# Products of the identity placed between the waits of five normalisations and of the delta rule's last steps

## What was changed

The twelve products at the start of a normalisation become eight, then four behind the wait for the statistics' first four steps, four behind each variance, four behind each square root and two behind the scale. That is 22 products in all, and 30 in the normalisation that also writes its rows out. At the end of the delta rule 27 products are added: 16 before the last `y_turn`, with the waits for the squares, their means and their roots between them, three between it and the last `y_out`, and eight after that.

```diff
+def keep_awake(nc, ident, out, n):
+
+    for _ in range(n):
+        nc.tensor.matmul(out, ident[:, :], ident[:, :], start=True, stop=True)
...
-            for _ in range(AWAKE):
-                nc.tensor.matmul(bank[0][:, 0, :], ident[:, :], ident[:, :], start=True, stop=True)
+            keep_awake(nc, ident, bank[0][:, 0, :], 8)
+            pe.wait_ge(step, tiles)
+            keep_awake(nc, ident, bank[0][:, 0, :], 4)
+            for k in range(1 if rows_out is None else 2):
+                pe.wait_ge(var_ready, k + 1)
+                keep_awake(nc, ident, bank[0][:, 0, :], 4)
+                pe.wait_ge(std_ready, k + 1)
+                keep_awake(nc, ident, bank[0][:, 0, :], 4)
+            pe.wait_ge(scale_ready, 1)
+            keep_awake(nc, ident, bank[0][:, 0, :], 2)
             for t in range(tiles):
                 pe.wait_ge(xn_ready, t + 1)
...
             y_out(GROUPS - 1, TPB - 2)
+            for done, n in ((ysq_ready, SLOTS * TPB * GROUPS), (yms_ready, TPB * GROUPS), (yrs_ready, TPB * GROUPS)):
+                keep_awake(nc, ident, bankY[:, 0:P], 4)
+                pe.wait_ge(done, n)
+            keep_awake(nc, ident, bankY[:, 0:P], 4)
             y_turn(GROUPS - 1, TPB - 1)
+            keep_awake(nc, ident, bankY[:, 0:P], 3)
             y_out(GROUPS - 1, TPB - 1)
+            keep_awake(nc, ident, bankY[:, 0:P], 8)
```

## The computation

```python
def _layernorm(x, axis=-1, eps=1e-05):
    m = jnp.mean(x, axis=axis, keepdims=True)
    v = jnp.var(x, axis=axis, keepdims=True)
    return (x - m) / jnp.sqrt(v + eps)
...
            def step(S, inp):
                qt, kt, vt, gt, bt = inp
                S = S * jnp.exp(gt)[..., None]
                err = jnp.einsum('bhk,bhkv->bhv', kt, S)
                delta = bt[..., None] * (vt - err)
                S = S + kt[..., None] * delta[:, :, None, :]
                ot = jnp.einsum('bhk,bhkv->bhv', qt, S)
                return (S, ot)
...
            gate = (hidden_states @ Wg + bg).reshape(B, T, H, DV)
            y = o * jax.nn.silu(gate)
            y = y * jax.lax.rsqrt(jnp.mean(y * y, -1, keepdims=True) + EPS) * norm_w
            return y.reshape(B, T, H * DV) @ Wo
```

## Where the time went without the edit

| | us |
|---|---|
| time, median of 3 runs | 1016.02 |
| lowest and highest | 1015.9, 1024.84 |
| the profiled execution's own time | 1011.7 |
| its span on the slowest core (core 5) | 1009.9 |
| PE busy in that span | 847.3 (84%) |
| DVE busy | 550.0 (54%) |
| products of the identity at L221, busy | 23.0 |

### One profiled run, no edit

The page is one execution under the profiler, slowest core; times in us unless marked ns, Lnnn a source line. Parts: engine busy times, 40 slices in busy tenths (PEclk is TensorE's granted clock), DMA queues, the critical chain, the costliest instruction groups (busy, mean ns, idle before and its releaser), DMA issues. The chain is left out here.

```text
span 1009.9 us, 22945 instructions; the slowest of 8 cores (987.4 to 1009.9 us)
## 1 busy us (share of the span) xinstructions
PE 847.3 (84%) x9259; PEld 619.3 (61%) x9259; DVE 550.0 (54%) x1248; ACT 436.6 (43%) x1194; POOL 386.6 (38%) x343
## 2 busy tenths in 40 slices
PE   5655888978989778897788779568998999997898
PEld 3224776657766567665777645435555666666787
DVE  5856664777747678476753223359874233334311
ACT  2543463654626447365363322228872433333111
POOL 0548650596705877058762010185401000000122
PEclk9797787998879879799788779789998999997999
DMA  4156812068020681306537033134900035000560
GB/s 132 73 148 147 220 32 56 1 182 227 12 76 1 158 217 40 82 1 156 162 126 216 8 99 87 53 94 123 275 12 1 0 84 184 1 1 1 123 211 32
DMA packets 57049, 97.24 MB, mean 96 GB/s; under 512 B 8112, under 2 KB 24272, under 8 KB 56784
## 3 DMA queue, kind: packets, MB, share of 16 engines
q1 hardware_dynamic: 56288, 94.46, 34.2%
q0 software_dynamic: 384, 1.05, 0.3%
q10 hardware_dynamic: 272, 0.26, 0.1%
HBM read 89.58 MB, written 7.62 MB: 96 GB/s over the span
## 5 line engine op out<-in xcount | busy, mean ns | idle before, releaser
L677 POOL TENSOR_TENSOR KQ<-KT,dec 128x512 f32<-128x512 f32 x128 | 180.8, 1445 | 24.7 <-DMA dec<-decay 24.7
L938 PE MATMUL bankP<-XT,W 128*128 128x512 f32 x192 | 100.8, 652 | 19.2 <-DVE VT L1310 9.5
L824 ACT ACTIVATE Qd<-Rc 32x256 f32<-32x256 f32 x160 | 66.0, 412 | 61.8 <-DVE Rc L1453 60.1
L2079 POOL TENSOR_TENSOR e_sg<-e_sg,e_share 128x256 f32<-128x256 f32 x16 | 11.5, 725 | 207.0 <-DMA e_share_rem<-share 178.5
L938 PE MATMUL bankQ<-KQ 128*32 128x32 f32 (+2 forms) x2944 | 56.1, 215 | 34.6 <-issue 21.1
L938 PEld LDWEIGHTS bankQ<-KQ 128*32 128x32 f32 (+1 forms) x2944 | 50.2, 124 | 47.7 <-issue 30.8
L718 POOL TENSOR_TENSOR yrs<-yms,mhalf 128x4 f32<-128x4 f32 x16 | 16.2, 1014 | 155.4 <-DVE yms L1331 155.4
L938 PEld LDWEIGHTS bankP<-XT,W 128*128 128x128 f32 x192 | 35.7, 206 | 56.6 <-issue 28.7
L1380 DVE TENSOR_TENSOR KQ<-QT,dec 128x1024 f32<-128x1024 f32 x28 | 40.8, 1459 | 38.3 <-DMA dec<-decay 37.8
L2716 ACT ACTIVATE c_s<-c_s,c_nmax 128x512 f32<-128x512 f32 x64 | 45.9, 717 | 22.4 <-DVE c_nmax L2794 22.4
L2019 PE MATMUL e_bank_up<-XT_hid,e_gu 128*128 128x256 f32 (+1 forms) x216 | 50.0, 388 | 3.5 <-DVE e_hT L2091 2.8
(11 more groups left out here) (343 smaller groups left out, 2068.8 us busy)
## 6 DMA issues: line engine op xcount, KB each, us to landing
dec<-decay SPq DMA_DIRECT2D x144, 256.0 KB, 5.7
s_all<-in_L_ffn_all SPq DMA_DIRECT2D x9, 768.0 KB, 11.6
e_gu<-in_L_ffn_gate_up SPq DMA_DIRECT2D x9, 736.0 KB, 9.0
l_W<-in_L_ffn_kv_wT SPq DMA_DIRECT2D x8, 512.0 KB, 10.2
e_dn<-in_L_ffn_down SPq DMA_DIRECT2D x9, 384.0 KB, 10.0
decay<-KQ SPq DMA_DIRECT2D x9, 256.0 KB, 2.1
W<-in_L_attn_Wv SPq DMA_DIRECT2D x4, 512.0 KB, 8.2
W<-in_L_attn_Wk SPq DMA_DIRECT2D x4, 512.0 KB, 6.8
```

The costliest lines, as they stand in the source:

```text
L677: last = nc.gpsimd.tensor_tensor(out[:, v], a[:, v], b[:, v], ALU.mult)
L824: last = nc.scalar.activation(Qd[near(j), eight(h), near(j)], Rc[near(j), eight(h), :], ACT.Copy)
L938: return nc.tensor.matmul(out, lhsT, rhs, start=first, stop=last)
```

## On the chip

New time over old: 1.0111, so slower.

The changed kernel took 1029.02 us (median of 6 runs, 1026.08 to 1041.8) against 1017.76 us before (6 runs). The ratio is 1.0111, with a 95% interval of 1.0068 to 1.0154: 11.3 us slower. In the later measurements the kernel before had medians of 1030.55 and 1055.57 us, because some executions were slowed by a lower clock on some cores; so ratios of the others are used, and the one kernel without a ratio is read only on the cores that were not slowed.

A forecast was written before the change was run, and what follows sets the result against it. Each normalisation was taken as a chain over all engines that the next block waits for, with added products delaying the turns. 7 + 2.3 - 4 gave about +5 us: 1021 us, 1010 to 1029 in 8 cases of 10.

The forecast's parts named there:

- first, third and last normalisation: In these three, ten more products at full clock, 2.4 us, stand in front of the turns; all counted, 7 us.
- fourth normalisation: Here eighteen more products fill an idle stretch first, and about 2.3 us remain.
- second normalisation: Here 22 products at full clock, 5.3 us, replace twelve in 5.25 us: no difference.
- end of the delta rule: Clock holds: turn 0.4 us later, output product 1.9 shorter, eight products behind it (1.9, 0.5 hidden) give 1.4 back.
- clock given back in later blocks: After the normalisations, two half-clock stretches of 10 and 6 us could give some 5 and 2.5; 4 us counted.
- delta rule itself: The block before its changed end; the prediction's sum holds no term for it.

## Afterwards

### Why the prediction was wrong

The prediction was 1021 us, 5 us slower than before, with a range up to 1029; measured were 1029.02 us, 11.3 us slower. The direction was right, and so was the mechanism: more products of the identity in front of the turns delay the turns. The sum was too small. Of the 8.0 us between 1021 and 1029.02, 1.7 are the kernel before itself, which took 1017.76 us in the six runs of the comparison and 1016.02 in the three known before; the other 6 are the change.

**The main cause.** The normalisations became longer by the added products, 11.0 us in five (31.9 to 42.8 us, mean of the cores). With the change in the normalisations alone the kernel was 1.57% slower (interval 1.13 to 2.01), with the same waits but only twelve products 0.17% (minus 0.42 to 0.76), and with the products at the end of the delta rule alone it stood at 0.9976 of before (0.9924 to 1.0028). With all the products in one piece, without a wait between them, the normalisations took 41.3 us on four cores that had taken 31.9. TensorE works in order, and the first row is ready about 3 us after a normalisation begins (4.6 us in the fourth). Twelve products fit into this time at 2.4 GHz (2.92 us) but not at 1.2 GHz (5.4 us); 22 fit at neither (5.15 and more). The waits between them don't bind, since each has been met before TensorE reaches it.

The terms, as predicted and as the traces have them (us, mean of eight cores; after minus before):

| term | predicted | measured |
|---|---|---|
| first, third and last normalisation | +7 | +2.5, +2.6, +2.8 = +7.9 |
| fourth normalisation | +2.3 | +2.1 |
| second normalisation | 0 | +1.05 |
| end of the delta rule | 0 | -0.3 |
| clock given back in later blocks | -4 | about -4, see below |
| delta rule itself | not in the sum | +3 between the means of the traces, open |

**The step that failed in the normalisations: that the second would not change, as 22 products at full clock take 5.3 us and the twelve had taken 5.25.** The row with 5.25 us came from core 5, the only core of that trace that entered this block at 1.2 GHz and took 6.9 us. The others took 5.6. This is core 6 of the kernel before, in the same view:

```profile
565.57 2.92 PE L221 MATMUL n_bank<-ident 128*128 128x128 f32 x24 [0.79 <-PEq L342]
...
568.80 1.91 PE L225 MATMUL n_bank<-ident,n_xn 128*128 128x128 f32 x8 [0.31 <-ACT n_xn L213]
```

At full clock the twelve had been hidden, and the 22 are not: 6.8 us on every core after. With 0.9 more than predicted in the first, third and last and 0.2 less in the fourth, this is 1.7 us of the missing 6.

**What came back.** The prediction counted 4 us of regained clock in two stretches at half clock, one of 10 us at the start of the sorted experts and one of 6 us at the start of the latent attention. Nothing certain came back in the first: over all traces with twelve products in a normalisation the sorted experts took 72.1 us, with 22 71.8, and both had 21 to 25 us of it at 1.2 GHz. The low clock only falls elsewhere, as in these windows of core 6 after the change (stretch, length, busy time of PE, its weight loads, DVE, ACT and POOL, then the granted clock and the DMA):

```profile
600.00:610.00 10.00, 10.00 (x34) 5.39 (x34) 4.66 (x23) 4.99 (x10) 1.70 (x2) 0.83 0.03 9
610.00:620.00 10.00, 4.80 (x24) 3.50 (x22) 2.02 (x5) 1.43 (x4) 2.42 (x3) 0.85 0.54 170
```

The last block was shorter instead: 78.5, 80.3, 79.2 and 78.4 us in the four traces with twelve products, 76.4 and 76.9 in the two with 22, with 3.1 to 5.2 us at 1.2 GHz against 1.8. Together with 0.7 in the attention, 0.6 in the latent attention and 0.4 in the sorted experts this makes the 4 us. So the size of this term was right by luck: the two blocks it was counted in gave 1.0 us of it.

**The term that was put at nothing.** The delta rule, over half the time, was taken as fixed. It isn't: 556.1 us in the first trace of the kernel before and 564.0 us in the second. The first trace, whose rows carried the prediction, was the luckier one. The four traces with the old normalisations have a mean of 561.2 us, the two with the new ones 564.5. These 3 us would bring the sum near the measured 11.3 (11.0 - 0.3 - 4 + 3 = 9.7, inside the interval of 7 to 16 us that 0.68% to 1.54% make), but they are smaller than the difference between two executions of one kernel, so whether the change lengthens the delta rule stays open. The length goes together with the granted clock: over 48 core traces (six executions, all but that of the kernel with the products in one piece) the length of the block and the time in it at 1.2 GHz correlate at 0.90, with 0.39 us for each us at the low clock. Which of the two sets the other no run separates.

**How much of the 11.3 us is explained.** The terms are means over the cores, the time is that of the slowest core. The mean span of the eight cores, over the executions that the ratios use, is 1008.9 us for the kernel before (11 executions of the later measurements; its first trace had 999.9), 1016.8 for the changed kernel (5), 1020.2 with the new normalisations alone (4), 1005.8 with the products at the end of the delta rule alone (7) and 1008.8 with the waits and twelve products (7), with standard errors of 0.4 to 1.3. The changed kernel's mean core thus lost 7.9 us, give or take 1, beside a sum of 6.7 without the delta rule's 3 us and 9.7 with them; as those executions of the kernel before were measured at a later time, this doesn't decide between the two sums. What the slowest core lost beyond the 7.9 us stays open.

**The end of the delta rule** went nearly as predicted. Sixteen products in the 3.4 us where TensorE had been idle kept its clock at 2.4 GHz, and the output product fell from 3.55 us (mean of the cores, 3.78 on the slowest) to 1.99; the eight products behind it took 1.3 us of that back, because they end after the last addition and the block ends with them. The turn behind the sixteen came 0.04 us later and not 0.4, since they start before the idle time does. The added products also let the second normalisation begin at full clock: with the new normalisations alone it took 8.1 us, with both parts 6.8.

### What to carry to other kernels

Work that is there only to keep the TensorE clock up must end before the real operand is ready, counted at the clock that the block begins with: here 3 us, or twelve of these products at full clock. A wait that is already met when the engine reaches it doesn't pace anything; filler behind it is simply in front of the real work, and filler behind the last real product delays a block that ends with all its engines. Before one core's row of a short stretch carries a term, look at the same row on the other cores, and take a second trace of a long block before calling its length fixed.

### What the runs showed that was not expected

- Two executions of one kernel differ by 8 us in the mean length of the delta rule over eight cores (556.1 and 564.0), and the cores of one execution by up to 27 us in it (548.3 to 575.5, with the products at the end of the delta rule alone), with the granted clock as the only difference found. The Trainium skill ("TensorE: Matmul & The Clock Gate", Part 1) warns, for the start of a kernel, that the number of products that run at the lower clock differs from run to run; the traces show such a difference deep in a kernel too, with 137 us of the block at 1.2 GHz in one execution and 157 in the other (mean of the cores).
- A stretch at half clock that TensorE fills completely (10 us at 0.50, busy 10.00) was not removed by keeping the engine busy before it: the low stretches moved within the sorted experts, and their sum there stayed between 21 and 25 us (mean of the cores, six traces).
